# Keys and values of 24 head pairs of layer 1 made in layer 0's expert phase

### What does this kernel compute?

```python
def _L0_ffn_ref(x, Wg, W1, W2, W3):
    ...
    scores = (x_flat @ Wg.T).T
    top_vals, token_idx = jax.lax.top_k(scores, capacity)
    ...
def _L1_xattn_ref(x, mem_keys, mem_values, mem_mask, Wq, Wk, Wv, Wo, inv_temp):
    ...
    q = (x @ Wq).reshape(b, t, H, D).transpose(0, 2, 1, 3)
    k = (mem_keys @ Wk).reshape(b, s, H, D).transpose(0, 2, 1, 3)
    v = (mem_values @ Wv).reshape(b, s, H, D).transpose(0, 2, 1, 3)
    ...
    topk_vals = jax.lax.top_k(scores, TOPK)[0]
    threshold = topk_vals[..., -1:]
    ...
x = x + _L0_xattn_ref(_layernorm(x, axis=-1), ctx_1024, ctx_1024, L0_xattn_W1, L0_xattn_W2, 16)
x = x + _L0_ffn_ref(_layernorm(x, axis=-1), L0_ffn_Wg, L0_ffn_W1, L0_ffn_W2, L0_ffn_W3)
x = x + _L1_xattn_ref(_layernorm(x, axis=-1), ctx_1024, ctx_1024, mask_BxS2_bf1, L1_xattn_Wq, ...)
...
```

### What was edited?

For pairs 3 and 7 of each batch from 4 on (24 pairs), layer 1's keys and values are made in the expert phase: three pairs ahead of the search's first product, one behind the product of each round, one behind the product after the rounds, four behind its last transposes. ScalarE copies each from one of three banks into one of four buffers, SyncE stores it in DRAM (256 KB), and layer 1 loads keys and values (128 KB each) at the pair's turn. The contexts (256 KB a batch) come into two buffers, the first two at the start of the phase. Layer 1's attention weights are loaded at the end of layer 0's attention. Layer 2 still makes 33 pairs early, nine of them other ones (pairs 5, 6, 7 of batches 5, 8, 11 in place of pair 7 of batches 4 to 12). All numbers of `TIMES` are new.

```diff
 MAGIC = 12582912.0
 LAYERS = ("a_", "f_", "c1_", "f1_", "c2_", "f2_", "x6_", "m_")
 CAP = 512
+EARLY1 = [8 * b + g for b in range(4, B) for g in (3, 7)]
+EARLY2 = [8 * b + g for b in (5, 8, 11) for g in (5, 6, 7)] + list(range(8 * B - 24, 8 * B))
 PIECES = ((0, 2), (2, 8), (8, 16), (16, 32))
 
 
...
@@ -29,9 +31,9 @@
 EARLIER = (
     ("a", "add c0 c1 c2 consts exp fold foldp idb inv max n0 n1 norm oT outp par pt0 pt1 pvp q qp rs "
            "scaled seed sp tp v w x0 x1 x2 x3 xT xTp xs zero zeroed"),
-    ("f", "acc dnp ex gp hT iota ix ixp mk mkw mv mx mxp neg norm oh p2v qd qm qr qs qw rs sc sct seed sh tri upp v2p w0 w1 wg xT "
+    ("f", "acc dnp ex gp hT iota ix ixp kc0 kc1 kep kes0 kes1 kes2 kes3 kev mk mkw mv mx mxp neg norm oh p2v qd qm qr qs qw rs sc sct seed sh tri upp v2p w0 w1 wg xT "
            "xTp xgT xgp xn0 xn1 xn2 xn3 ys"),
-    ("c1", "add best c0 c1 cut inv kept neg norm oT prp pt pvp qk qkp rs sc scaled seed small sp sum "
+    ("c1", "add best c0 c1 cut inv kept lk0 lk1 lv0 lv1 neg norm oT prp pt pvp qk qkp rs sc scaled seed small sp sum "
            "tp v vp weight xT xTp z"),
     ("f2", "add bias norm p q rs seed w xT xTp"),
     ("c2", "add bias c0 c1 ep es0 es1 ev exp inv lk0 lk1 lv0 lv1 neg norm oT prp pt pvp qk qkp rs scaled seed small sp tp v vp xT xTp"),
...
         walk(self.order, {"load_x": load_x, "fetch": fetch, "empty": empty, "ahead": lambda e: experts.load_expert(sp, e)})
+        load_cross(c, sp, 1)
         sp.wait_ge(sig("a_xs"), 16 * 12)
...
@@ -606,6 +610,8 @@
         self.HT = w2(4, 512)
         self.SH = w2.many(2, 512)
         self.YS = w2.many(2, 4, D)
+        self.CX, self.KV = [self.XG[i][:, 0:2, :] for i in range(2)], [self.HT[:, i, :] for i in range(4)]
+        self.early_b = sorted({m // 8 for m in EARLY1})
 
     def hidden_bank(self, e, j):
 
@@ -628,7 +634,14 @@
 
     def sync(self, sp):
         c, sig, a = self.c, self.c.sig, self.c.a
+
+        def context(j):
+            sp.e.dma_start(self.CX[j % 2], c.cv[:, :, 256 * self.early_b[j]:256 * self.early_b[j] + 256]
+                           ).then_inc(sig(f"f_kc{j % 2}"), 16)
+
         sp.e.dma_start(self.Wg, a["WgT"].rearrange("(k p) e -> p k e", p=128)).then_inc(sig("f_wg"), 16)
+        context(0)
+        context(1)
         xnv = self.xn_d.rearrange("(t p) c -> p t c", p=128)
         for b in range(B):
             sp.wait_ge(sig("f_norm"), 2 * b + 2)
@@ -640,7 +653,6 @@
         sp.wait_ge(sig("f_sct"), 32)
         for i in range(4):
             sp.e.dma_start(self.acc_v[:, 8 * i:8 * i + 8, :], c.x[:, 8 * i:8 * i + 8, :]).then_inc(sig("f_acc"), 16)
-        load_cross(c, sp, 1)
 
         def raw(i):
             sp.wait_ge(sig("f_qd"), i)
@@ -651,6 +663,13 @@
         sp.e.dma_start(self.mk[0:16, :], a["mask"]).then_inc(sig("f_mk"), 16)
         sp.e.dma_start(self.w8.rearrange("p (k n) -> p k n", k=2),
                        a["w8T"].bitcast(U8).rearrange("(k p) n -> p k n", p=128)).then_inc(sig("f_mk"), 16)
+        for i, m in enumerate(EARLY1):
+            sp.wait_ge(sig("f_kev"), i + 1)
+            sp.e.dma_start(c.kv_d[0][i], self.KV[i % 4]).then_inc(sig(f"f_kes{i % 4}"), 16)
+            j = self.early_b.index(m // 8) + 2
+            if m // 8 not in [k // 8 for k in EARLY1[i + 1:]] and j < len(self.early_b):
+                sp.wait_ge(sig("f_kep"), i + 1)
+                context(j)
         for e in range(2, 8):
             self.load_expert(sp, e)
             if e >= 6:
@@ -710,6 +729,7 @@
                     in_=self.YS[e % 2][:, i, :], in_offset=None,
                     compute_op=ALU.add).then_inc(sig(f"sa{e % 2}"), 16)
 
+        g.wait_ge(sig("f_kep"), len(EARLY1))
         gather(0)
         gather(1)
         for e in range(8):
@@ -733,8 +753,20 @@
             s.wait_ge(sig("f_gp"), b + 1)
             s.e.activation(self.scT[0:8, 256 * b:256 * b + 256], c.ps[0:8, 3 + b % 2, 0:256],
                            ACT.Copy).then_inc(sig("f_sc"), 1)
+
+        def early(i):
+            if i >= 4:
+                s.wait_ge(sig(f"f_kes{i % 4}"), 16 * (i // 4))
+            s.wait_ge(sig("f_kep"), i + 1)
+            s.e.activation(self.KV[i % 4], c.ps[:, 5 + i % 3, :], ACT.Copy).then_inc(sig("f_kev"), 1)
+
+        for i in range(9):
+            early(i)
         s.wait_ge(sig("f_neg"), 1)
         s.e.activation(self.EX, self.S2, ACT.Exp, bias=self.sm[:, 9:10]).then_inc(sig("f_ex"), 1)
+
+        for i in range(9, len(EARLY1)):
+            early(i)
 
...
@@ -784,7 +816,26 @@
             hand += 1
             p.wait_ge(sig("f_v2p"), hand)
 
+        made = 0
+
+        def early():
+
+            nonlocal made
+            i, m = made, EARLY1[made]
+            made += 1
+            j = self.early_b.index(m // 8)
+            _, wk, wv, _ = cross_weights(c, 1)
+            p.wait_ge(c.sig("w1"), 64)
+            p.wait_ge(sig(f"f_kc{j % 2}"), 16 * (j // 2 + 1))
+            p.wait_ge(sig("f_xT"), B)
+            p.wait_ge(sig("f_kev"), i - 2)
+            bank = ps[:, 5 + i % 3, :]
+            keys_of(p, bank[:, 0:256], self.CX[j % 2], wk, m % 8)
+            values_of(p, bank[:, 256:512], self.CX[j % 2], wv, m % 8).then_inc(sig("f_kep"), 1)
+
         sm = self.sm
+        for _ in range(3):
+            early()
         take()
         p.wait_ge(sig("f_tri"), 1)
         mm(ps[:, 0, 0:1], self.BLK, sm[:, 0:1], start=True, stop=True).then_inc(sig("f_p2v"), 1)
@@ -813,6 +866,8 @@
         for hh in range(2):
             i = tr(ps[:, 4, 128 * hh:128 * hh + 128], self.U[:, 128 * hh:128 * hh + 128], c.idf[:])
         i.then_inc(sig("f_p2v"), 1)
+        while made < len(EARLY1):
+            early()
         take()
 
         def indices(e):
...
@@ -859,6 +914,7 @@
             for i2 in range(2):
                 bank = ps[:, 5 + i2, :]
                 p.wait_ge(sig("f_ys"), 2 * e + i2 - 1)
+                p.wait_ge(sig("f_kev"), len(EARLY1))
                 for i in range(2):
                     for hc in range(4):
                         k = mm(bank[:, 256 * i:256 * i + 256],
@@ -1072,6 +1128,8 @@
         for e in range(8):
             ws, ys = self.IX[e % 4][1], self.YS[e % 2]
             v.wait_ge(sig("f_dnp"), 2 * e)
+            for i in range(4):
+                v.wait_ge(sig(f"f_kes{i}"), 16 * len(range(i, len(EARLY1), 4)))
             for hc in range(4):
                 v.wait_ge(sig("f_sh"), 4 * e + hc + 1)
                 v.wait_ge(sig("f_upp"), 8 * e + 2 * hc + 2)
@@ -1119,8 +1177,23 @@
     return ra(2, 1024), ra(2, 1024), ra(2, 1024), ra(8, D)
 
 
+def keys_of(p, out, cx, wk, g):
+
+    for cc in range(2):
+        i = p.e.matmul(out, wk[:, cc, 128 * g:128 * g + 128], cx[:, cc, :], start=(cc == 0), stop=(cc == 1))
+    return i
+
+
+def values_of(p, out, cx, wv, g):
+
+    for kc in range(2):
+        for cc in range(2):
+            i = p.e.matmul(out[:, 128 * kc:128 * kc + 128], cx[:, cc, 128 * kc:128 * kc + 128],
+                           wv[:, cc, 128 * g:128 * g + 128], start=(cc == 0), stop=(cc == 1))
+    return i
+
+
 AFTER = 43
@@ -1139,10 +1212,9 @@
         self.QT, self.KV = w.many(2, 256), w.many(2, 512)
         self.KT = [kv[:, 0:256] for kv in self.KV]
         self.VV = [kv[:, 256:512].rearrange("p (k n) -> p k n", k=2) for kv in self.KV]
-        self.early = [] if first else [8 * b + g for b in range(B) for g in range(8) if g in EARLY.get(B - b, EARLY[0])]
-        self.batches = sorted({m // 8 for m in self.early})
-        if self.early:
-            self.kv_d = c.nc.dram_tensor("keys_values", (len(self.early), 128, 512), F32).ap()
+        self.early, self.kv_d = (EARLY1, c.kv_d[0]) if first else (EARLY2, c.kv_d[1])
+        self.early = [m for m in self.early if m < 8 * B]
+        self.batches = [] if first else sorted({m // 8 for m in self.early})
         self.EE = w.many(4 if first else 3, 2, 256)
...
@@ -1185,11 +1257,10 @@
                             ("scores select best remove keep blend weights inverse scale turn", items),
                             ("pv project", pairs)):
             steps.update({p + n: slots for n in name.split()})
-        if self.early:
-            first = {j: self.early_up_to(j) for j in range(len(self.batches))}
-            steps[p + "early_fetch"] = [((j,), first[j]) for j in first]
+        steps[p + "load_k"] = steps[p + "load_v"] = [((m,), 2 * m + at) for m in self.early]
+        if self.batches:
+            steps[p + "early_fetch"] = [((j,), self.early_up_to(j - 1) if j >= 2 else -2) for j in range(len(self.batches))]
             steps[p + "early"] = [((i,), i) for i in range(len(self.early))]
-            steps[p + "load_k"] = steps[p + "load_v"] = [((m,), 2 * m + at) for m in self.early]
         return steps
...
@@ -1261,7 +1332,8 @@
 
         def kept(m):
             i = self.early.index(m)
-            sp.wait_ge(sig(f"es{i % 2}"), 16 * (i // 2 + 1))
+            if self.batches:
+                sp.wait_ge(sig(f"es{i % 2}"), 16 * (i // 2 + 1))
```

(21 more changed lines are left out.)

### Where does the old version spend its time?

One profiled execution on the slowest core, in us unless ns is written; L12 is line 12 of the kernel. 1 busy time (PEld: TensorE's weight loads), 2 busy tenths in 40 slices (PEclk: granted clock), 3 DMA queues, 4 the chain that ended last, 5 costly groups with the idle time before them and its releaser, 6 DMA issues.

```text
span 3400.1 us, 64074 instructions
## 1 busy us (share of the span) xinstructions
PE 3054.0 (90%) x19271; PEld 2171.8 (64%) x19271; DVE 2635.0 (77%) x9773; ACT 2362.7 (69%) x7233; POOL 2178.4 (64%) x4151
## 2 busy tenths in 40 slices
PE   8999946968979999999999999999999989799994
PEld 5666624546756776776666666666676655576784
DVE  5666655537999999999999999999999965455345
ACT  6777711106889999999989999989999876232221
POOL 5666602435877887887887887887887765104226
PEclk9999977988999999999999999999999999898998
DMA  3220041543100000000000000000000011101788
GB/s 126 91 81 20 8 165 49 132 130 125 54 29 4 5 4 8 5 4 8 7 6 9 8 6 9 8 6 9 8 6 6 14 32 42 41 19 50 223 282 298
DMA packets 133183, 181.47 MB, mean 53 GB/s; under 512 B 11971, under 2 KB 110300, under 8 KB 132700
## 3 DMA queue, kind: packets, MB, share of 16 engines
q1 hardware_dynamic: 120422, 152.19, 13.8%
q0 software_dynamic: 12288, 25.18, 2.7%
q10 hardware_dynamic: 128, 0.00, 0.0%
HBM read 119.52 MB, written 56.24 MB: 52 GB/s over the span
## 4 chain that ended last, share of the span: by engine, by line
DVE 35%; PE 25%; ACT 11%; POOL 6%; issue 6%; DMA 3%; SPq 1%; POOLq 0%; ACTq 0%; DVEq 0%
DVE s_W L1384 6%; DVE s_W L1388 5%; DVE s_W L1370 3%; DVE s_W L1366 3%; DVE s_W L1401 3%; DVE s_W L1375 3%; PE ps L1593 2%; ACT s_W L1503 2%; PE ps L1551 2%; PE ps L1617 2%; PE ps L1605 2%; PE ps L1627 1%; PE ps L1560 1%; PE ps L864 1%; PE ps L2715 1%
## 5 line engine op out<-in xcount | busy, mean ns | idle before, releaser
L1306 POOL TENSOR_SCALAR s_W<-s_W 128x256 f32<-128x256 f32 x512 | 586.9, 1146 | 76.5 <-ACT s_W L1477 28.6
L1384 DVE MATCH_REPLACE8 s_W<-s_W 128x256 f32<-128x256 f32 x1024 | 409.4, 406 | 0.0
L1593 PE MATMUL ps<-s_W 64*128 64x256 f32 x2048 | 361.6, 430 | 29.6 <-DVE s_x L1741 10.7
L1388 DVE MAX8 s_W<-s_W 128x8 f32<-128x256 f32 x1024 | 378.9, 410 | 0.0
L1310 POOL TENSOR_TENSOR s_W<-s_W 128x256 f32<-128x256 f32 x512 | 363.2, 730 | 20.5
L1605 PE MATMUL ps<-s_idf,s_W 128*128 128x128 f32 x2048 | 327.5, 283 | 28.3 <-ACT s_W L1494 21.8
L1511 ACT ACTIVATE s_W<-ps 128x512 f32<-128x512 f32 x512 | 305.5, 597 | 36.8 <-PE ps L1605 32.8
L1605 PEld LDWEIGHTS ps<-s_idf,s_W 128*128 128x128 f32 x2048 | 228.1, 141 | 158.5 <-issue 105.1
L1503 ACT ACTIVATE s_W<-ps,s_W 128x256 f32<-128x256 f32 x512 | 239.0, 477 | 93.4 <-DVE s_W L1401 92.8
L1617 PE MATMUL ps<-s_W 128*64 128x256 f32 x2048 | 264.8, 392 | 17.8 <-ACT s_W L1511 12.2
L1331 POOL TENSOR_SCALAR s_W<-s_W 128x256 f32<-128x256 f32 x512 | 249.8, 500 | 45.0 <-DVE s_W L1406 45.0
(11 more groups left out here) (395 smaller groups left out, 8142.5 us busy)
## 6 DMA issues: line engine op xcount, KB each, us to landing
s_W<-in_ctxT SPq DMA_DIRECT2D x76, 256.0 KB, 2.6
s_RA<-in_L_expert SPq DMA_DIRECT2D x36, 514.0 KB, 5.4
s_RC<-in_L_expert SPq DMA_DIRECT2D x18, 514.0 KB, 5.4
keys_values<-s_W SPq DMA_DIRECT2D x33, 256.0 KB, 2.0
s_W<-keys_values SPq DMA_DIRECT2D x66, 128.0 KB, 2.1
s_RC<-expert_in SPq DMA_DIRECT2D x31, 256.0 KB, 4.2
expert_in<-s_W SPq DMA_DIRECT2D x4, 1280.0 KB, 6.2
expert_out<-s_RB SPq DMA_DIRECT2D x20, 256.0 KB, 5.1
```

Of the source, the lines that this page charges most:

```text
L1306: at.append(g.did(g.e.tensor_scalar(cm[:, h, :], sc[:, h, :], sm[:, 48 + 8 * h + 7:48 + 8 * h + 8], NEG, ALU.is_lt, ALU.mult)))
L1384: cut_at.append(v.did(v.e.match_replace(out=cut[:, h, :], in_to_replace=m8[rnd][h], in_values=cut[:, h, :], imm_value=-3e38)))
L1388: i = v.e.max(m8[rnd + 1][h], cut[:, h, :])
L1593: i = mm(out[:, h, 0:256], q[64 * h:64 * h + 64, :], k[64 * h:64 * h + 64, :], start=True, stop=not first)
```

### What were the times without the change?

| | |
|---|---|
| median of 3 runs | 3403.05 us (3402.04 to 3405.6) |
| profiled execution, its own time | 3401.87 us |
| its span | 3400.1 us |
| PE busy (share of the span) | 3054.0 us (90%) |
| DVE busy | 2635.0 us (77%) |
| ACT busy | 2362.7 us (69%) |
| POOL busy | 2178.4 us (64%) |
| chain that ended last | DVE 35%, PE 25%, ACT 11%, POOL 6% |

### Did it help?

Change in run time: +0.76%.

The change made the kernel slower: 3431.41 us (8 runs, 3427.89 to 3435.63) beside 3406.42 us of the kernel before on the same chips, a ratio of 1.0076 with a 95% interval of 1.0065 to 1.0087, 25 us. The profiled execution took 3427.22 us, its span is 3425.5 us against 3400.1 us.

The account below looks back on a forecast made before the run. VectorE's idle 3.4% of about 1,900 us, some 65 us, was taken to bound the gain in layers 1 and 2. From 3403 us, 21 us less there and 12 us more in the search gave 3394 us, range 3370 to 3420 us.

Parts of the forecast that it names:

- the gain from the moved work: Layers 1 and 2 together: a third to a half of TensorE's 51 us lies on the chain, 21 us less.
- The third term, the search: Search with the 24 pairs added: stall and slow rounds, less what a warmer clock gives back, 12 us more.
- a 10 us stall of the fifth pair: Search: its context queues on SyncE behind stores of x and gT; it waits until about 481 us, some 10 us.
- 4 us for slow rounds: Search: a few slow rounds behind the fifth pair's wait add 4 us.
- 2 us back: End of the search's added work: a warmer clock gives back about 2 us.
- a pair of 2.13 us: Search: one pair's keys and values fit TensorE's 2.3 us idle per round at full clock, not at half (4.3 us).
- the 51 us: Layers 1 and 2: TensorE time of 24 pairs' keys and values, 2.13 us a pair by their records.
- VectorE as the limit: Layers 1 and 2: VectorE keeps all its work, so its idle 3.4%, some 65 us, is the most to gain.
- The strongest way to slower: VectorE alone sets layers' phase, 5 us gain; search at half clock, 2 us more in 16 rounds plus stall: 3440 us.

### Why was the prediction wrong?

The forecast was 3394 us, 9 us below the 3403 us it started from, and the kernel came out 25 us slower, beyond the range of 3370 to 3420 us. Two steps failed, and each makes up about half of these 34 us: the gain from the moved work was put at 21 us and was 5 to 9 us, and the new order of the work stood in the sum with nothing and cost about 17 us. The third term, the search, was off by 2 us.

**What the measured 25 us are.** The main cause is the new order of the work in layers 1 and 2, the new numbers of the order table with the new choice of layer 2's early pairs: with the old ones put back and all else left, the kernel took 3414.36 us instead of 3431.41 us, 17 us less (ratios to before 1.0025 and 1.0076; the two traces differ by 13.6 us). The second cause is the search, 13.7 us longer in the trace. Against them stands a gain of only some 5 us from the work moved away. In the spans: 1.2 us ahead of the search, 13.7 us in it, 3.2 us up to the first MAX8 of layer 1 (0.6 us with the old order), 7.5 us in the phase (13.0 us for the order, less 5.5 us gained), 25.6 us in all; the spans differ by 25.4 us. With both causes undone, the ratio to before was 0.9992 (0.9983 to 1.0002).

**Why the search got longer: the cause right, the sum close because two misses cancelled.** The prediction put 12 us on it: a 10 us stall of the fifth pair, whose context queues on SyncE behind the stores of x and gT, 4 us for slow rounds, 2 us back. The trace shows a stall of 13.87 us, until 486.4 us and not 481 us, then one round of 4.45 us and one of 2.65 us, and later ones of 2.60 us instead of 2.8 us, at a granted clock of 1.00 where it was 0.50. The whole search got 13.7 us longer, so the stall was put 3.9 us too short, and what the slow rounds cost beyond what the fast ones gave back, put at 2 us, came to nothing. The context was issued at 479.34 us, and the wait for it ended 7.1 us later: its own way through the busy DMA engines was missing in the forecast. With the stores of x and gT put behind the pairs' transfers the stall was gone, the gathers began 16.2 us earlier, and the kernel took 12 us less by the ratios (7 us in the trace). So at full clock a pair of 2.13 us does fit behind a round's product, as was said; the stall is the order of the queue. The Trainium skill, in "TensorE: Matmul & The Clock Gate", Part 1, tells of a gate that passes half or all pulses of a 2.4 GHz clock by how busy the engine has been. This trace agrees: the granted clock was 0.50 from 486.4 to 494.45 us, right behind the 13.87 us of waiting, and 1.00 from 497.1 us on, behind work without a gap.

**What the moved work is worth: wrong, the first step that failed.** "I put a third to a half of the 51 us on it: 21 us less" was two to four times too large. With the 24 pairs' keys and values simply left out of the kernel before, nothing added anywhere, it took 9 us less (ratio 0.9973), and the phase of layers 1 and 2 shrank by 5.2 us; moved away, with the old order, it shrank by 5.5 us, and by 7.0 us with the stores of x behind the pairs' stores as well. The 51 us add up the matmul records and overstate the busy time too: TensorE's fell by 35 us. The step read a TensorE that is busy 191.63 us of 200 us as nearly full. It is not full in the sense that work taken out comes back as time. The Trainium skill warns of just that reading in "Perfetto Trace Analysis", § Identifying the Most-Contended Engine: matmuls are pipelined, their busy share is a poor measure of how near its limit TensorE is, and the arithmetic rate reached and the weight loads' share are to be used instead. In the kernel before the weight loads were busy 687.47 us of 1000 us and the matmuls 950.35 us; the small gain agrees with the lower share.

**VectorE as the limit: half right.** The prediction named VectorE's work, which is untouched, as the bound of any gain. By the phase in the traces VectorE is nearer to the path than TensorE: with 128 of its MATCH_REPLACE8 left out its busy time fell by 37 us and the phase by 15 us in the profiled execution, against 5 us for TensorE's 35 us. The medians, 8 us less and 9 us less, do not separate the two. VectorE does not set the phase alone either, and with both kinds of work left out the gain was 19 us, the plain sum. What sets the pace may be ScalarE (busy 916 us of 1000), GpSimd (821 us), or the time that an item needs from engine to engine in a fixed order; no run tells these apart, and this stays open.

**The new order: not in the sum at all, the second step that failed.** The change puts new numbers on the whole order table, and the prediction gave that no term, neither gain nor loss, and no reason for it. Measured, it was worth more than either thing that was in the sum: 17 us, against 13.7 us for the search and 5 to 9 us for the moved work. Which of its numbers, or whether layer 2's other choice of early pairs, costs the 17 us was not tried. Subtracting the starts of the first MAX8 of the same item in the two traces, layer 1's items run 13.5 us behind those of before at item 24 and 19.0 us at item 33, where layer 2's early pairs are made, then 16.6 us at item 64, 20.8 us at item 192 and 22.9 us at item 255; with the old order the shift lies between 13.7 and 16.3 us up to item 192 and is 9.4 us at item 255. At item 64 the two orders are level again (16.6 and 16.3 us), so what is lost where the early pairs are made is made up by then. The loss gathers behind item 64, and most of it behind item 192: 7.1 us there, 13.5 us at item 255.

**The strongest way to slower** was half the story: it had the phase give 5 us (measured 5.5 us), but of the 42 us that it charged the search, 32 us were for half clock in every round, which the 2.60 us rounds refute.

### What carries over to other kernels?

Before work is moved out of a phase, leave it out of the old kernel and time that: here one such run bounds the gain at 9 us. Busy 95% and 96% of the time, TensorE gave back 5 to 9 us for 35 us less busy time, and VectorE 8 to 15 us for 37 us. A new order table is a change of its own, with a price of its own, and is timed apart from the change that came with it. What fills an engine's gaps must have its inputs queued ahead of the bulk transfers, for an engine that walks its list in order passes each late input on to the critical product behind it: here 13.87 us.

### What did the runs show of the hardware?

- Filling TensorE's gaps made the critical work itself faster: a round of the search took 2.60 us with a pair between its products at granted clock 1.00, and 2.8 us with nothing between them at 0.50; the product's own record fell from 0.59 to 0.38 us.
- The bulk stores only move the contention. Issued ahead of the pairs they cost a 13.87 us wait; behind them they share the DMA engines with the gathers (share 1.03 at 341 GB/s in 530 to 545 us, against 0.18 before), and of the 16 us won in the search 5 were lost by the last gather and 9 by the first MAX8 of layer 1.
- Leaving out 128 instructions of 406 ns each, 52 us by their records, lowered VectorE's busy time by 37 us only, and leaving out 288 matmuls, 51 us by their records, lowered TensorE's by 35 us. Neighbouring records overlap (in the kernel before, a MATCH_REPLACE8 of 0.40 us starts at 1501.24 us and the next record at 1501.56 us); that this is the whole of the difference was not shown. Busy time to be won is not the sum of the records.
